# Normalising the attention result in query rows instead of in head columns

**Profiler page.** How to read it: one execution, slowest core, us unless ns; L and a number is a source line. 1 busy time by engine, 2 the same in 40 slices (tenths; PEclk the granted TensorE clock), 3 DMA queues, 4 the chain that set the end, 5 groups by cost and what they waited for, 6 DMA issues and landing times.

```text
span 582.5 us, 14912 instructions
## 1 busy us (share of the span) xinstructions
PE 528.5 (91%) x5480; PEld 391.4 (67%) x5481; DVE 411.7 (71%) x843; ACT 239.7 (41%) x447; POOL 205.1 (35%) x214
## 2 busy tenths in 40 slices
PE   2698889999899999999989998999899989999876
PEld 0387767667687677766766676757675767767555
DVE  3867885866877655486688768875888589755544
ACT  0246448413664217732264126421652167414421
POOL 9800123815170022371527243633454254301000
PEclk9999989999999999999999999999999999999869
DMA  7930003120312000302030303030303030000000
GB/s 250 328 132 3 1 1 106 30 109 17 107 31 106 0 0 14 105 30 106 14 105 28 108 14 105 28 108 6 113 28 108 0 119 16 0 1 15 1 0 15
DMA packets 18659, 35.08 MB, mean 60 GB/s; under 512 B 1660, under 2 KB 1760, under 8 KB 18636
## 3 DMA queue, kind: packets, MB, share of 16 engines
q1 hardware_dynamic: 18636, 34.78, 18.2%
HBM read 33.14 MB, written 1.64 MB: 60 GB/s over the span
## 4 chain that ended last, share of the span: by engine, by line
PE 62%; DVE 17%; issue 13%; POOL 5%; DVEq 2%; ACT 1%; POOLq 0%
PE psS L1066 10%; PE psK L1066 10%; PE psB L1047 8%; PE psK L1161 5%; PE psA L1035 4%; PE psK L1170 3%; POOL ctx_lo L427 3%; DVE tile_max L837 3%; PE psS L1302 2%; PE psS L1256 2%; DVE marked L921 2%; DVE near L915 2%; PE psK L1268 2%; PE psS L1191 1%; PE psA L1222 1%
## 5 line engine op out<-in xcount | busy, mean ns | idle before, releaser
L427 POOL TENSOR_TENSOR ctx_lo<-ctx,ctx_hi 128x512 f16<-128x512 f32 x90 | 110.5, 1262 | 0.0
L1066 PE MATMUL psK<-ctx_hi 128*128 128x256 f16 (+1 forms) x176 | 58.1, 330 | 14.7 <-POOL ctx_lo L427 14.6
L488 POOL TENSOR_TENSOR diag<-strip,ident_half 128x128 f32<-128x128 f32 x32 | 17.7, 559 | 148.8 <-ACT strip L547 148.8
L1066 PE MATMUL psK<-ctx_lo,ctx_hi 128*128 128x256 f16 (+1 forms) x176 | 57.9, 329 | 0.0
L1066 PE MATMUL psK<-ctx_hi,ctx_lo 128*128 128x256 f16 (+1 forms) x176 | 57.8, 329 | 0.0
L555 ACT ACTIVATE u_hi<-psA 128x400 f16<-128x400 f32 x28 | 14.1, 504 | 99.6 <-PE psA L1035 99.5
L775 DVE TENSOR_TENSOR u_lo<-psA,u_hi 128x400 f16<-128x400 f32 x28 | 16.1, 575 | 47.2 <-ACT u_hi L555 47.2
L648 ACT ACTIVATE probs<-psS,mask_cur 128x400 f32<-128x400 f32 x72 | 40.0, 595 | 12.9 <-PE psS L1260 12.9
L498 POOL TENSOR_TENSOR rstd<-moments,power 100x1 f32<-100x1 f32 x8 | 4.4, 554 | 112.7 <-DVE moments L943 112.7
L1066 PE MATMUL psS<-ctx_hi 128*128 128x128 f16 (+1 forms) x176 | 43.8, 273 | 0.0
L1066 PE MATMUL psS<-ctx_hi,ctx_lo 128*128 128x128 f16 (+1 forms) x176 | 43.8, 272 | 0.0
(11 more groups left out here) (279 smaller groups left out, 1397.5 us busy)
## 6 DMA issues: line engine op xcount, KB each, us to landing
ctx<-in_ctx SPq DMA_DIRECT2D x23, 768.0 KB, 4.8
ctx<-in_ctx SPq DMA_DIRECT2D x7, 512.0 KB
xq<-in_x SPq DMA_DIRECT2D x8, 200.0 KB
xr<-in_x SPq DMA_DIRECT2D x8, 200.0 KB
out<-pts SPq DMA_DIRECT2D x8, 200.0 KB
ctx<-in_ctx SPq DMA_DIRECT2D x21, 72.0 KB
k_stash<-in_L_xattn_Wq SPq DMA_DIRECT2D x1, 1024.0 KB, 9.7
k_stash<-in_L_xattn_Wk SPq DMA_DIRECT2D x1, 1024.0 KB, 11.9
```

Source lines behind the costliest of these rows:

```text
L427: pool.tensor_tensor(ctx_lo[0:rows, i + t, :], landing(c, o)[0:rows, t, :], ctx_hi[0:rows, i + t, :], ALU.subtract).then_inc(lo_ready, 1)
L488: pool.tensor_tensor(diag[:, i * P:i * P + P], strips[i][:, 0:P], ident_half[:], ALU.mult).then_inc(diag_ready, 1)
L1066: last = nc.tensor.matmul(strip_banks[k % 2][:, 0:D - k * P], left[:, c, k * P:k * P + P], right[:, c, k * P:D], start=i + j == 0, stop=False)
```

**Starting point.**

- time, median of 3 runs: 581.55 us (580.61 to 582.37)
- profiled execution: 584.27 us, span 582.5 us
- TensorE busy: 528.5 us, 91% of the span
- TensorE weight loads: 391.4 us, 67%
- VectorE busy: 411.7 us, 71%
- ScalarE busy: 239.7 us, 41%
- GpSimd busy: 205.1 us, 35%
- chain that ended last: TensorE 62%, VectorE 17%, issue 13%, GpSimd 5% of the span

**Task.**

```python
def _L0_xattn_ref(hidden_states, vision_features, attention_mask, Wq, bq, Wk, bk, Wv, bv, Wo, bo, ln_g, ln_b):
    scores = jnp.einsum('blhd,bvhd->bhlv', Q, K) / np.sqrt(HD).astype(np.float32)
    scores = jnp.where(mask, scores, -jnp.inf)
    attn = jax.nn.softmax(scores, axis=-1)
    ctx = jnp.einsum('bhlv,bvhd->blhd', attn, Vv).reshape(B, L, H)
    attn_out = ctx @ Wo.T + bo
    x = hidden_states + attn_out
    mu = jnp.mean(x, axis=-1, keepdims=True)
    var = jnp.mean(jnp.square(x - mu), axis=-1, keepdims=True)
    return (x - mu) / jnp.sqrt(var + 1e-05) * ln_g + ln_b

def _L1_xattn_ref(xyz, points, w_center, w_neighbor):
    sq = jnp.sum(xyz * xyz, axis=1)
    d2 = sq[:, :, None] + sq[:, None, :] - 2.0 * jnp.einsum('bdn,bdm->bnm', xyz, xyz)
    _, idx = jax.lax.top_k(-d2, k)
    for i in range(NUM_BLOCKS):
        shortcut = points
        p = _lrelu(points)
        g = _group_point(p, idx_t)
        c = jnp.einsum('oi,bin->bon', w_center[i], p)
        gn = jnp.einsum('oi,bikn->bokn', w_neighbor[i], g)
        points = (c + gn.sum(axis=2)) / (K + 1.0) + shortcut
    return points
```

**Change tried.** The two halves of the attention result (even and odd groups of four heads) are turned to query rows by four fp32 transposes each. There the sums are columns: VectorE takes the reciprocal and multiplies each head's 16 channels by it. ScalarE makes the fp16 leading part, VectorE the remaining part, TensorE turns both back in fp16, and ScalarE copies them out. The sum, gather and spread products and their constants go. The neighbour rows are visited in the order 2, 0, 1, 3, with the result after two of them (before: after three of four, in order); the remaining part comes after the first step of the third row. On ScalarE both later context conversions of the next batch now follow the query copies; before, one stood ahead of the result's last copy. On TensorE three of the four query chunks of the next batch stand ahead of the first turn back (before: two ahead of the spread). The mirror transposes go to other places in their banks. GpSimd's conversions within a load run from the last tile to the first.

```diff
-        compact = sb("compact", [P, 2, P])
-        sum_rows = ident[:].rearrange("p (j r) -> p j r", j=GH)[:, :, HD]
...
-        rec = sb("rec", [L, NH])
-
-        weighted, ctxn32 = (probs[:, h:h + GH, :].rearrange("p h l -> p (h l)") for h in (0, GH))
+        rec = sb("rec", [L, 2, KC, GH])
+
+        ctxn32 = probs[0:L, 0:2 * GH, :].rearrange("p h l -> p (h l)")[:, 0:D]
...
+        turned_banks = [psS[0], psA]
...
+        NEAR_ORDER = (2, 0, 1, 3)
+        RESULT_AT = 2
+        MIRROR_HOME = {1: (1, 3 * P), 2: (0, 0), 3: (1, 0)}
...
-                        for t in range(t0, t1):
+                        for t in reversed(range(t0, t1)):
...
-                    sc.wait_ge(comp_done, b)
+                    sc.wait_ge(turned_done, b * 2)
                 for e in range(2):
                     sc.wait_ge(pv_done[e], before + n)
                     sc.activation(pv[:, e, :], psK[e][:, 0:KC * L], ACT.Copy).then_inc(pv_ready, 1)
                 if not last:
                     x_turned(b + 1)
-                sc.wait_ge(comp_done, b + 1)
+
+                sc.wait_ge(ctxn32_ready, b * 2 + 2)
                 if not first:
-                    sc.wait_ge(ctxn32_ready, b)
-                sc.activation(weighted, psA[:, 0:KC * L], ACT.Copy).then_inc(weighted_ready, 1)
-                if not last:
-                    convert(b + 1, range(2, LOADS - 1))
-
-                sc.wait_ge(ctxn32_ready, b + 1)
+                    sc.wait_ge(rows_turned, b * 2)
+                sc.activation(ctxn_rows[:, 0, :], ctxn32, ACT.Copy).then_inc(rows_hi_ready, 1)
                 if not first:
                     sc.wait_ge(o_done, b)
-                sc.activation(ctxn[0][:].rearrange("p t l -> p (t l)"), ctxn32, ACT.Copy).then_inc(ctxn_hi_ready, 1)
+                for part, ready in enumerate((ctxn_hi_ready, ctxn_ready)):
+                    sc.wait_ge(rows_turned, b * 2 + part + 1)
+                    sc.activation(ctxn[part][:].rearrange("p t l -> p (t l)"), psB[:, 0:KC * L].bitcast(F16)[:, part * KC * L:(part + 1) * KC * L],
+                                  ACT.Copy).then_inc(ready, 1)
                 if not last:
                     queries(b + 1)
-                    convert(b + 1, range(LOADS - 1, LOADS))
+                    convert(b + 1, range(2, LOADS))
...
                 def result():
-                    tiles = None
-                    v.wait_ge(sums_done, b + 1)
-                    v.reciprocal(rec[:], psS[0][0:L, 0:NH]).then_inc(rec_ready, 1)
-                    v.wait_ge(rec_ready, b + 1)
-                    if not first:
-                        v.wait_ge(spread_done, b)
-                    leads, rests_of = (rec_wide[:, e, :].rearrange("p (h d) -> p h d", d=HD) for e in range(2))
-                    v.tensor_scalar(leads, rec[:].unsqueeze(2).to_broadcast([L, NH, HD]), REC_UP, None, ALU.mult).then_inc(rec_wide_ready, 1)
-                    v.wait_ge(rec_wide_ready, b * 2 + 1)
-                    v.scalar_tensor_tensor(rests_of, rec[:].unsqueeze(2).to_broadcast([L, NH, HD]), REC_UP, leads,
-                                           ALU.mult, ALU.subtract).then_inc(rec_wide_ready, 1)
-                    if not last:
-                        tiles = tiles_of(v, b + 1)
-                    v.wait_ge(spread_done, b + 1)
-                    if not first:
-                        v.wait_ge(ctxn_hi_ready, b)
-                    v.wait_ge(weighted_ready, b + 1)
-                    v.tensor_tensor(ctxn32, weighted, psS[0][:, 0:KC * L], ALU.mult).then_inc(ctxn32_ready, 1)
-                    v.wait_ge(ctxn_hi_ready, b + 1)
-                    v.tensor_tensor(ctxn[1][:].rearrange("p t l -> p (t l)"), ctxn32, ctxn[0][:].rearrange("p t l -> p (t l)"),
-                                    ALU.subtract).then_inc(ctxn_ready, 1)
-                    return tiles
+                    for e in range(2):
+                        v.wait_ge(turned_done, b * 2 + e + 1)
+                        v.reciprocal(rec[:, e], turned_banks[e][0:L, :].rearrange("l (t j r) -> l t j r", j=GH, r=VC)[:, :, :, HD]).then_inc(rec_ready, 1)
+                    for e in range(2):
+                        v.wait_ge(rec_ready, b * 2 + e + 1)
+                        v.scalar_tensor_tensor(ctxn32.rearrange("l (t e j d) -> l t e j d", e=2, j=GH, d=HD)[:, :, e],
+                                               turned_banks[e][0:L, :].rearrange("l (t j r) -> l t j r", j=GH, r=VC)[:, :, :, 0:HD], O_UP,
+                                               rec[:, e].unsqueeze(3).to_broadcast([L, KC, GH, HD]), ALU.mult, ALU.mult).then_inc(ctxn32_ready, 1)
+
+                def result_rests():
+
+                    v.wait_ge(rows_hi_ready, b + 1)
+                    v.wait_ge(ctxn32_ready, b * 2 + 2)
+                    v.tensor_tensor(ctxn_rows[:, 1, :], ctxn32, ctxn_rows[:, 0, :], ALU.subtract).then_inc(rows_lo_ready, 1)
                 if not first:
                     v.wait_ge(adjT_done, b * KC)
                 v.wait_ge(sq_ready, b + 1)
-                for i in range(KC):
+                for at, i in enumerate(NEAR_ORDER):
                     lower = i * P
-                    if i == KC - 1 and not last:
-
-                        tiles = result()
+                    if at == RESULT_AT and not last:
+
+                        result()
+                        tiles = tiles_of(v, b + 1)
                     if i:
-                        v.wait_ge(mirror_done, b * 2 + (1 if i < KC - 1 else 2))
-                        o = (0, 0, P, 0)[i]
-                        v.tensor_tensor(near[:, 0:lower], psG[i // (KC - 1)][:, o:o + lower], sq_half[:, 0:lower], ALU.subtract)
+                        v.wait_ge(mirror_done, b * 2 + (1 if i == 2 else 2))
+                        g, o = MIRROR_HOME[i]
+                        v.tensor_tensor(near[:, 0:lower], psG[g][:, o:o + lower], sq_half[:, 0:lower], ALU.subtract)
                     v.wait_ge(strip_ready, b * KC + i + 1)
                     v.tensor_tensor(near[:, lower:D], strips[i][:], sq_half[:, lower:D], ALU.subtract).then_inc(near_ready, 1)
-                    v.wait_ge(near_ready, b * KC + i + 1)
+                    if at == RESULT_AT and not last:
+                        result_rests()
+                    v.wait_ge(near_ready, b * KC + at + 1)
                     carried(v)
                     v.max(near8[:], near[:]).then_inc(near8_ready, 1)
-                    v.wait_ge(near8_ready, b * KC + i + 1)
+                    v.wait_ge(near8_ready, b * KC + at + 1)
                     carried(v)
                     v.match_replace(marked[:], near8[:], near[:], TAKEN).then_inc(marked_ready, 1)
-                    v.wait_ge(marked_ready, b * KC + i + 1)
+                    v.wait_ge(marked_ready, b * KC + at + 1)
                     v.scalar_tensor_tensor(adj[:, i, :], marked[:], TAKEN, ident_wide[:, D - P - i * P:2 * D - P - i * P],
                                            ALU.is_equal, ALU.add).then_inc(adj_ready, 1)
                 if last:
                     result()
+                    result_rests()
...
-                for i in range(1, KC):
-                    o = (0, 0, P, 0)[i]
+                for i in (2, 1, 3):
+                    g, o = MIRROR_HOME[i]
                     for r in range(i):
-                        last = nc.tensor.transpose(psG[i // (KC - 1)][:, o + r * P:o + r * P + P], strips[r][:, (i - r) * P:(i - r) * P + P], ident[:])
+                        last = nc.tensor.transpose(psG[g][:, o + r * P:o + r * P + P], strips[r][:, (i - r) * P:(i - r) * P + P], ident[:])
                     if i >= KC - 2:
                         last.then_inc(mirror_done, 1)
...
                 for e in range(2):
                     pe.wait_ge(pv_ready, b * 2 + e + 1)
                     for t in range(KC):
-                        h = t * HPT + e * GH
-                        last = nc.tensor.matmul(psS[0][0:L, h:h + GH], pv[:, e, t * L:t * L + L], sum_rows, start=True, stop=True)
-                    if e == 1:
-                        last.then_inc(sums_done, 1)
-                    last = nc.tensor.matmul(psA[:, 0:KC * L], compact[:, e, :], pv[:, e, :], start=e == 0, stop=e == 1)
-                last.then_inc(comp_done, 1)
+                        last = nc.tensor.transpose(turned_banks[e][0:L, t * P:t * P + P], pv[:, e, t * L:t * L + L], ident[:])
+                    last.then_inc(turned_done, 1)
                 if not last_batch:
-                    pe.wait_ge(near_ready, b * KC + KC - 1)
-                    queries(b + 1, range(0, KC // 2))
-
-                pe.wait_ge(rec_wide_ready, b * 2 + 2)
-                for t in range(KC):
-                    for e in range(2):
-                        last = nc.tensor.matmul(psS[0][:, t * L:t * L + L], rec_wide[:, e, t * P:t * P + P], ident_16[0:L, 0:L], start=e == 0, stop=e == 1)
-                last.then_inc(spread_done, 1)
+                    pe.wait_ge(near_ready, b * KC + 1)
```

(59 more changed lines are left out.)

**Outcome.** Run time went up by 1.3%.

The changed kernel takes 590.68 us (median of 4 runs, 589.75 to 590.82), the kernel before 581.73 us beside it. The ratio is 1.0132, with a 95% interval of 1.0102 to 1.0161: slower by 1.3%, where 578.3 us was forecast. The profiled execution has a span of 589.0 us (before 582.5).

The account below looks back on a forecast made before the run. VectorE's row, from neighbour search over attention result to layer norm, was taken to set a middle batch's pace. Terms 2.5 - 1.0 + 1.3 + 0.4 = 3.2 us won gave 578.3 us, between 571 and 583.

Parts of the forecast that it names:

- The result comes earlier: Middle batch: reciprocal at about 295.2 us, output product at 298.3 instead of 301.85, ending about 301.6, 3 us earlier.
- ScalarE takes the gain back: Middle batch: turned, query and both context conversion copies on ScalarE let the activation copy start at 305.3 instead of 305.61 us.
- From there to the time: 0.3 us, perhaps 0.7 with the shorter VectorE row, won in each of about five middle batches: 2.5 us.
- The size of a middle batch: Each of about five middle batches gains 0.3 us, perhaps 0.7 with the shorter VectorE row.
- The first and the long batch lose 0.5 us each: Where VectorE idled before the result, a neighbour row of 3 us now stays behind it: 0.5 us lost in each.
- The last batch wins 1.3 us: Sum products to output product take about 4.1 us instead of 5.6; the second turn gives 0.2 back: 1.3 us won.
- The memset that went wins 0.4 us: Kernel start: one memset fewer ahead of the first conversions wins perhaps 0.4 us.
- The way to the other side: Strongest counter-case: late second turned copy makes ScalarE's conversions end after 305.6, pushing every next tile back 0.8 us: about 585 us.

**Why the prediction was wrong.**

The main cause of the measured outcome: TensorE's clock fell to half (granted 0.5 to 0.6 in the stretch, from 1.00) during the key products of the next batch's first tile in six of seven batch changes. They took 4.1 to 5.1 us instead of 2.7, and a fall made a batch's stretch 2.3 us longer (60.70 against 58.36 us for the same work). With twelve filler products that nobody reads behind each output product, which bring the keys no earlier, the clock held in all seven, those six stretches were together 12.4 us shorter, and the kernel took 579.96 us instead of 590.68.

Point by point:

- **The result comes earlier: right.** It was said that in a middle batch the output product would start 3.5 us and end 3 us earlier. Counted from the end of the second result copy (ScalarE's copy of the product with the values out of psK), it starts after 4.2 us instead of 7.4 (3.2 us earlier) and ends after 7.1 instead of 10.1.
- **ScalarE takes the gain back: right for a middle batch.** The forecast was that the activation copy, the copy of the next tile's transposed context for which the keys wait, would start 0.3 us earlier, since both context conversions now stand between the query copies and it. It starts 0.2 us earlier (10.90 instead of 11.12 us after the second result copy). In the first and the long batch (0 and 2), however, it starts 1.4 and 1.2 us later than before (10.30 instead of 8.90 and 9.06 us). There VectorE had sat idle ahead of the reciprocals before (7.53 and 11.67 us), so no neighbour row held the result up.
- **From there to the time: the step that failed.** The prediction had 0.3 to 0.7 us won in each of about five middle batches, "2.5 us", as if TensorE's work behind that point took as long as before. It gave the clock no term. With the output product ending 3 us earlier and the activation copy at nearly the same time, TensorE had nothing to do for 2.7 us of the 4.4 us between the output product and the keys (in five changes pauses of 1.38 to 1.40 us ahead of the transposes and 1.31 to 1.47 us behind them; in the first and the last 1.12 and 1.64, 0.96 and 1.78 us; before, one of 0.30 to 0.40 us at most). The earlier finish thinned TensorE's work, and the clock fell: where 2.5 us were to be won, the falls cost about 12 us. The Trainium skill ("TensorE: Matmul & The Clock Gate", section "A second HAM failure mode: psum-queue depth-cycling") tells of a kernel in which short idle times between groups of matmuls make the clock swing; this trace agrees, with pauses of 1.4 us and key groups of 1.9 instead of 1.05 us.
- **The size of a middle batch: mis-sized the other way.** Where the clock held, a batch's stretch became 1.2 us shorter (59.55 to 58.36), and not 0.3 to 0.7. About 0.3 us of it lie ahead of the keys (11.55 instead of 11.89 us after the second result copy) and 0.8 us between them and the next batch's second result copy (46.8 instead of 47.7 us); no run took this part apart.
- **The first and the long batch lose 0.5 us each: not confirmed in size.** Their stretches grew by 3.6 and 2.5 us. With 2.3 us for the fall, which is an estimate from the middle batches, 1.3 and 0.2 are left. With twelve filler products and the clock held, the long batch's stretch was 69.67 us, 0.1 us over the 69.53 before. The first's 1.3 us is not all the change's: its stretch also begins at the lower clock, until 81.1 us instead of 79.1, for a reason that no run shows.
- **The last batch wins 1.3 us: it won 5.0.** The way to the output product became 1.7 us shorter (1.5 was said). The output product itself took 3.0 us instead of 5.35, since there the clock stood at 1.00 and not at 0.50; 1.0 us came from what lies behind it. That the clock stood well there is luck as far as is known: with twelve filler products in the earlier batches the stretch behind the last column sum was 47.3 us instead of 45.9.
- **The memset that went wins 0.4 us: not above the spread, and hidden.** The first keys started at 53.13 instead of 53.53 us, but the kernel before with only the conversions moved, which keeps the memset, had 53.34. They ran at the lower clock, 4.3 instead of 2.7 us, and the start became 1.2 us longer. Whether that is the change's doing is open: with six filler products, a kernel that is the same up to there, they took 2.7 us and the start was 74.28 us, 0.3 us shorter than before; with only the conversions moved in the kernel before they took 4.3 us too.
- **The way to the other side** named ScalarE's conversions, ending 0.8 us too late for every next tile, 585 us. The engine was the right one, the mechanism mostly not. With the order of the conversions alone moved in the kernel before, two batches in which the clock held were as long as before (59.56 against 59.53 us) though the copy came 1.1 us later; only a batch ahead of three tiles grew, by 1.2 us. That kernel took 595.8 us, with a fall in four of seven changes.

What shows that the clock is cause and not companion: with twelve filler products the keys start where they did (11.55 us after the second result copy), and the kernel takes 579.96 us instead of 590.68. What shows where the pause comes from: one conversion of 1.48 us moved back into ScalarE's wait inside the result takes the second pause away in five of seven batch changes and nearly in the other two, and the kernel takes 572.2 us, 1.8% less than before (ratio 0.9824, 0.9795 to 0.9853). So the change without this order on ScalarE was a gain, and the order cost more than that.

What stays open: which pauses make the clock fall. It held in one change of the seven with the same pauses (1.40 and 1.45 us) as in those where it fell, and with only the conversions moved in the kernel before it fell behind pauses of 0.35 and 0.84 us and held in the next change behind 0.29 and 0.84. The length and number of the pauses alone do not tell it.

Open as well is the pause of 1.4 us ahead of the transposes, which the trace puts down to nothing. In three kernels the transposes start 2.5 to 2.6 us after the end of the last part of the result: 304.94 less 302.40 before, 431.44 less 428.88 after, 418.23 less 415.67 with one conversion moved back. So the time looks fixed, and before the output product still filled most of it; what TensorE's queue does in it no run shows.

**What to carry to other kernels.**

An engine made earlier is worth little if the next wait is on another one, and on TensorE it can cost: add up the pauses that the change opens, and read the durations of the first matmuls behind them. When a result stage gets shorter, look at what filled the other engines' waits in it; a piece of independent work (here a conversion of 1.48 us in a wait of 1.33 us) belongs back there, and not ahead of the copy that TensorE waits for. Compare identical groups of matmuls before and after: here 1.05 against 1.9 us told the fallen clock at once, though the busy share (91% and 90%) and the mean clock (0.985 and 0.965) look alike.

**What the runs showed of the hardware.**

- In the changed kernel five batch changes had a pause of 1.38 to 1.40 us ahead of the context transposes and one of 1.31 to 1.47 us behind them. The granted clock fell to 0.5 in four of them and held in one.
- With only one such pause it held: 1.37 to 1.40 us ahead of the transposes in five of five changes (one conversion moved back), 1.38 to 1.41 us ahead of the keys in five of five (six fillers). But in the kernel before with moved conversions it fell in one change behind 0.35 and 0.84 us, and in the last behind a single pause of 1.39 us.
- A fall during the key products cost 2.3 us of the batch's stretch, both where the keys grew by 1.6 us (4.31 us) and where they grew by 2.4 us (5.07 us).
- Products that nobody reads made a kernel faster: 12 of 128x512 fp16 for each batch but the last, 2.75 us of TensorE each time, brought 590.68 down to 579.96 us.
